# One layer pair on one core: mixing and row inverse DFT of the spectral convolution rewritten

## The chip, the core and the metric

The kernel runs on one core of a Trainium2 chip. The core has TensorE (matrix products, from SBUF into the 8 banks of PSUM), VectorE, ScalarE and GpSimd, a sync engine SP that mostly issues transfers, and 16 DMA engines between DRAM and SBUF. Each engine follows its own instruction stream; semaphores order them. The metric is the device time of one execution in microseconds, lower is better.

## What is computed

Layer 0 normalises x per image in 16 groups of 2 channels, takes a 2-D real DFT of 512 x 512 points for each of 8 images and 32 channels, keeps 32 x 32 modes, multiplies each mode by its own 32 x 32 channel matrix, and transforms back; the result is added to x. Layer 1 normalises again, runs a recurrence down the rows (a convolution of 5 taps along the row, bias, relu, each row added to the next one's input), and adds its result.

```python
def _L0_conv_ref(x, W):            # x (8, 512, 512, 32), W (32, 32, 32, 32)
    xf = jnp.fft.rfft2(x, axes=(1, 2))
    low = xf[:, :modes, :modes, :]
    out_low = jnp.einsum('bxyc,xycd->bxyd', low, W.astype(xf.dtype))
    out_f = jnp.pad(out_low, ...)
    return jnp.fft.irfft2(out_f, s=(h, w), axes=(1, 2))
...
def step(carry, row):              # L1: scan over the 512 rows
    r = jax.nn.relu(conv_row(row + carry) + b)
    return (r, r)
...
x = x + _L0_conv_ref(_gn(x), L0_conv_W)
x = x + _L1_conv_ref(_gn(x), L1_conv_w, L1_conv_b)
```

## The kernel before

All data is float32, for which one product in the program is two weight loads and two products in the trace (1024 products of the mixing are 2048 records of each). There is no scheduler: every engine's order is written out in the kernel, with counting semaphores between engines, and a transfer is issued when its queue's engine comes to it. SBUF is one arena cut by hand, and a region is used again in a later stage as soon as its readers are done. The stages, in order:

- **Forward** (to about 800 us). SP streams x in tiles of 128 rows (L252). TensorE does the row DFT (L408), transposes (L419) and the column DFT (L431), ScalarE (L630) and VectorE (L751) square and sum for the group norm. The modes of each image go to DRAM (`modes_in`) and come back turned, channels on partitions, into XC: `turn_modes`, on GpSimd's queue for images 0 to 6 and on SP's for the last one, behind the 32 transfers of the weights (L264).
- **Statistics.** VectorE reduces the sums (L773), TensorE adds over partitions (L464, L465), VectorE works out the variance, ScalarE takes the root (L642), VectorE scales XC (L811).
- **Mixing** (L480). 1024 products of 32 x 16 by 32 x 32, one for each mode, in 16 steps of 64. A mode's quarter q uses rows and columns 32q of the array. In a step the quarters write four banks, and ScalarE takes a step out with four copies of 16 partitions (L649). The results O go to DRAM as `modes_out` (L273), ordered by ky first and kx second.
- **Reload.** SP loads O back (L291), for the sums of the second norm, and for each pair of images LV (L287), in pieces of 128 bytes, into two buffers. A pair's LV is block diagonal over two images, 128 x 128; GpSimd has written its zeros. VectorE changes signs (L820).
- **Row inverse DFT** (L497). Eight steps, each one pair of images and one half of the 512 rows: 32 products of 128 x 128 by 256 columns, one for each channel d, through four banks. ScalarE copies three of four out (L666), VectorE the fourth (L847), into VS, two buffers of 32 KB a partition, one element of each 128 bytes at a time. SP stores VS to DRAM as `row_spectra` (L303), in groups of 4 rows, so with runs of 512 bytes. Between its copies VectorE works out the image sums (L829 to L835) that give layer 1's norm.
- **Column inverse DFT and layer 1.** For row n TensorE makes y (L525) from a chunk of V (4 rows, `Vc`, four buffers), VectorE adds x (L897, L899, L900) to give x1, TensorE transposes it (L538), ScalarE normalises (L685). Nine rows are made ahead, then 512 steps of the recurrence run in the main loop: convolution (L562), relu (L676), next input (L908), transposes of r (L575), add and store (L922, L328). SP loads x in chunks of 4 rows (L321) and V (L316). Before the first nine rows it issues, in this order: two chunks of V, the store of step 6, x chunk 0, the store of step 7, x chunk 1, and after a wait for all stores the rest. `x1` lies over the buffers VS, `x_in` over LV.

The lines that set the waits around the change:

```python
# SP, L333-L342
for s in range(2):
    sp.wait_ge(v_stored[s], 3 * 32)
load_spectra(0, 0)
load_spectra(1, 1)
store_row_spectra(6)
load_rows(0, 0)
store_row_spectra(7)
load_rows(1, 1)
for s in range(2):
    sp.wait_ge(v_stored[s], 4 * 32)
# ScalarE, L657-L658: a buffer of VS is written again when its store has landed
if n >= 2:
    act.wait_ge(v_stored[n % 2], 32 * (n // 2))
```

## Time and profile before

| | |
|---|---|
| time, median of 3 runs | 3990.07 us (3987.79 to 3994.81) |
| the profiled execution | 3985.97 us, span 3984.3 us |
| TensorE products busy | 3679.7 us, 92% |
| VectorE, ScalarE busy | 2546.7 us (64%), 1930.8 us (48%) |
| chain that ended last | PE 79%, DMA 11%, SP's queue 6%, DVE 2% |
| mean granted clock of TensorE | 0.959 of full speed |
| main loop | from 1167.4 us on, 512 steps |
| VectorE's image sums, L829 to L835 | 15.4 + 9.4 + 17.2 + 1.2 + 9.6 = 52.8 us busy |
| row products L497, ScalarE's copies L666, VectorE's L847 | 139.6 us (512 records), 101.3 us (192), 38.4 us (64) |

The granted clock and the transfer rate over the span, in 40 slices of 99.6 us (a digit is tenths), show the stages:

```
PEclk9999999957879999999999999999999999999999
DMA  9999999947877767676767777777777676767774
GB/s 351 345 348 354 346 358 345 322 55 140 184 196 204 204 199 207 199 208 199 208 199 208 199 207 199 204 200 203 202 201 206 198 208 199 208 200 207 200 207 127
```

Slices 1 to 8 are the forward stage, slice 9 and 10 the mixing and reload, slices 10 to 12 the row inverse DFT, and from the last part of slice 12 the main loop runs. A share of busy time is a mean over all of these and says little of one of them.

### The profile page before, as it was taken

What the parts mean: (1) busy time and instruction counts of PE and PEld (TensorE: products, weight loads), DVE (VectorE), ACT (ScalarE), POOL (GpSimd) and SP (SyncE); (2) the same over time, 40 slices, a digit from 0 to 9 for tenths busy, and PEclk for the clock granted to TensorE, in tenths of its full rate; (3) what the DMA queues carried; (4) which work ended last, traced back from release to release, by engine and by line L of the source; (5) the groups of instructions that cost most, each with busy time, mean ns of one, the idle gap of its engine ahead of it and who ended that gap; (6) DMA issues with size and microseconds to landing.
All of it is one profiled execution on the core that took longest, in us unless ns stands there. A gap on an engine that the chain in (4) does not pass through costs nothing.

```text
span 3984.3 us, 89342 instructions
## 1 busy us (share of the span) xinstructions
PE 3679.7 (92%) x29964; PEld 1878.2 (47%) x29964; DVE 2546.7 (64%) x4789; ACT 1930.8 (48%) x3588; POOL 56.4 (1%) x96
## 2 busy tenths in 40 slices
PE   5888888845759999999999999999999999999998
PEld 1333333335635555555555555555555555555554
DVE  3555555515337777777777777777777777777775
ACT  4555555534524444444444444444444444444444
POOL 1000000000000000000000000000000000000000
PEclk9999999957879999999999999999999999999999
DMA  9999999947877767676767777777777676767774
GB/s 351 345 348 354 346 358 345 322 55 140 184 196 204 204 199 207 199 208 199 208 199 208 199 207 199 204 200 203 202 201 206 198 208 199 208 200 207 200 207 127
DMA packets 1308178, 891.95 MB, mean 224 GB/s; under 512 B 109872, under 2 KB 1223984, under 8 KB 1307824
## 3 DMA queue, kind: packets, MB, share of 16 engines
q1 hardware_dynamic: 1304960, 887.02, 74.8%
q0 software_dynamic: 3120, 3.76, 0.3%
q8 instruction: 45, 0.74, 0.1%
q14 instruction: 53, 0.43, 0.0%
HBM read 584.43 MB, written 306.18 MB: 224 GB/s over the span
## 4 chain that ended last, share of the span: by engine, by line
PE 79%; DMA 11%; SPq 6%; DVE 2%; issue 1%; ACT 0%; ACTq 0%; DVEq 0%
PE ps L562 33%; PE ps L575 13%; PE ps L525 13%; PE ps L538 11%; DMA arena<-in_x_dram 10%; PE ps L408 7%; SPq L252 2%; SPq L287 1%; SPq L303 1%; SPq L321 1%; PE ps L497 1%; SPq L264 1%; PE ps L480 1%; DMA row_spectra<-arena 1%; DVE arena L756 1%
## 5 line engine op out<-in xcount | busy, mean ns | idle before, releaser
L562 PE MATMUL ps<-arena,conv_w 64*64 64x512 f32 x12288 | 1417.2, 588 | 1.6 <-issue 1.0
L676 ACT ACTIVATE arena<-ps,bias 128x512 f32<-128x512 f32 x1024 | 688.0, 687 | 1439.1 <-DVE arena L908 1436.8
L908 DVE SCALAR_TENSOR_TENSOR arena<-ps,neg_bias,arena 128x512 f32<-128x512 f32 x1022 | 720.2, 746 | 639.1 <-PE ps L562 639.1
L562 PEld LDWEIGHTS ps<-arena,conv_w 64*64 64x64 f32 x12288 | 481.4, 132 | 839.5 <-issue 834.6
L685 ACT ACTIVATE arena<-ps,norm 128x512 f32<-128x512 f32 x1024 | 737.0, 774 | 54.3 <-PE ps L538 54.2
L922 DVE TENSOR_TENSOR arena<-ps,arena 128x512 f32<-128x512 f32 x1024 | 654.3, 680 | 3.3 <-PE ps L575 3.3
L575 PEld LDWEIGHTS ps<-tables,arena 128*128 128x128 f32 x4096 | 438.5, 141 | 416.7 <-issue 416.0
L408 PE MATMUL ps<-arena,tables 128*64 128x512 f32 x2048 | 507.4, 648 | 128.3 <-DMA arena<-in_x_dram 128.3
L525 PE MATMUL ps<-arena,tables 64*64 64x512 f32 x4096 | 562.4, 619 | 39.5 <-DVE arena L900 36.8
L630 ACT ACTIVATE arena<-arena 128x512 f32<-128x512 f32 x640 | 409.3, 644 | 353.7 <-DMA arena<-in_x_dram 344.3
L575 PE MATMUL ps<-tables,arena 128*128 128x128 f32 x4096 | 559.5, 280 | 0.4 <-DVE arena L922 0.4
L538 PE MATMUL ps<-tables,arena 128*128 128x128 f32 x4096 | 532.9, 273 | 0.0
L897 DVE TENSOR_TENSOR arena<-ps,arena 128x512 f32<-128x512 f32 x512 | 354.2, 692 | 201.1 <-PE ps L525 165.7
L538 PEld LDWEIGHTS ps<-tables,arena 128*128 128x128 f32 x4096 | 464.7, 141 | 6.7 <-issue 4.9
L408 PEld LDWEIGHTS ps<-arena,tables 128*64 128x64 f32 x2048 | 159.9, 148 | 440.0 <-issue 414.7
L751 DVE SCALAR_TENSOR_TENSOR arena<-arena 128x512 f32<-128x512 f32 x384 | 241.4, 691 | 123.3 <-DMA arena<-in_x_dram 123.1
L756 DVE COPY arena<-ps 128x512 f32<-128x512 f32 x128 | 88.5, 691 | 213.2 <-PE ps L408 213.2
L497 PE MATMUL ps<-tables,arena 128*128 128x256 f32 x512 | 139.6, 436 | 83.5 <-DVE arena L820 36.8
L899 DVE TENSOR_TENSOR arena<-ps,arena 128x256 f32<-128x256 f32 x512 | 212.1, 414 | 0.0
L900 DVE TENSOR_TENSOR arena<-ps,arena 128x256 f32<-128x256 f32 x512 | 212.0, 414 | 0.0
L497 PEld LDWEIGHTS ps<-tables,arena 128*128 128x128 f32 x512 | 125.1, 311 | 98.0 <-DVE arena L820 37.4
L525 PEld LDWEIGHTS ps<-arena,tables 64*64 64x64 f32 x4096 | 107.0, 132 | 130.8 <-issue 130.8
(69 smaller groups left out, 897.9 us busy)
## 6 DMA issues: line engine op xcount, KB each, us to landing
arena<-in_x_dram SPq DMA_DIRECT2D x256, 1024.0 KB, 9.6
arena<-in_x_dram SPq DMA_DIRECT2D x1024, 256.0 KB, 4.5
out_dram<-arena SPq DMA_DIRECT2D x1024, 256.0 KB, 3.5
row_spectra<-arena SPq DMA_DIRECT2D x16, 2048.0 KB, 22.1
arena<-row_spectra SPq DMA_DIRECT2D x128, 256.0 KB, 3.5
arena<-in_L_conv_W_dram SPq DMA_DIRECT2D x32, 128.0 KB, 4.3
arena<-modes_out SPq DMA_DIRECT2D x32, 128.0 KB, 4.2
modes_out<-arena SPq DMA_DIRECT2D x8, 256.0 KB, 6.2
```

Of the source, the lines that this page charges most:

```text
L408: last = nc.tensor.matmul(ps[(2 * i + blk) % 4][64 * half:64 * half + 64, :], dft_h[:, hh, :], tile[i % 2][:, hh, at:at + BANK], start=(hh ...
L497: nc.tensor.matmul(ps[n % 4][:, 0:VH], LV[i % 2][:, :, d], idft_h[:, VH * half:VH * (half + 1)], start=True, stop=True).then_inc(v_done, 1)
L525: ins = nc.tensor.matmul(ps[g][64 * half:64 * half + 64, :], idft_w[rows, at:at + 64], Vc[slot % 4][rows, :], start=True, stop=True)
L538: last = nc.tensor.transpose(ps[2 + k][:, at:at + P], x1[slot][:, g, h, qh, 2 * a:2 * a + 2, :].rearrange("p b n -> p (b n)"), ident)
L562: last = nc.tensor.matmul(ps[4 + g][to:to + 64, :], conv[rows, m, :], moving(g, m)[rows], start=(m == 0), stop=(m == 2))
L575: last = nc.tensor.transpose(bank[:, a, ::order, qh, :], r[g][t_slot % 2][:, at:at + P], ident)
L630: ins = nc.scalar.activation(squares_act[g % 2], flat[:, :, 2 * g:2 * g + 2], ACT.Square, accum_out=sq[:, bass.ds(at, 1)])
L676: nc.scalar.activation(r[g][t_slot % 2], ps[4 + g][:, :], ACT.Relu, bias=bias[:, 0:1]).then_inc(r_done, 1)
L685: nc.scalar.activation(gx[slot % 2][:, pair, k::2], ps[2 + k][:, :].rearrange("p (h n) -> p h n", h=2), ACT.Identity, scale=norm[:, 0, x, ...
L897: nc.vector.tensor_tensor(dst, y, src, ALU.add).then_inc(x1_done, 1)
L908: nc.vector.scalar_tensor_tensor(u[g][:, :, :, 1:P + 1], ps[4 + g][:, :].rearrange("p (a q j) -> p a q j", a=2, q=2), neg_bias[:, 0:1], gx ...
L922: nc.vector.tensor_tensor(dst, bank, v, ALU.add).then_inc(out_done, 1)
```

## The change

It rewrites what stands between the forward stage and the main loop.

- The weights are loaded by kx, in 128 transfers of 32 x 8 x 32 on SP's queue. The last image's `turn_modes` moves to ScalarE's queue. VectorE's reduction of the sums goes ahead of the last image's copies, and the sum over partitions is split in two.
- Mixing takes modes by kx; the four quarters of a step now write one bank (different partitions), four banks take turns, and one copy of 128 partitions takes a step out. `modes_out` is stored by kx.
- LV has a place for all pairs at once and is loaded in 16 transfers with runs of 4 KB, as 64 x 64 blocks with no zeros; O comes in 16 transfers with runs of 128 bytes, behind the first store of row spectra. GpSimd's zeros go.
- The row inverse DFT is cut into 16 units of 64 rows and four images, 128 products of 64 x 64 by 64 columns each, on four 64 x 64 tiles of the array. A turn of 8 channels fills two banks; three turns fit. ScalarE copies 6 of 8 banks of a unit, VectorE 2, 128 x 512 each. VS has five buffers of 16 KB. V in DRAM is grouped by 8 rows, runs of 1 KB; the V buffer for the column DFT holds 8 rows, two of them.
- SP stores units 0 to 13, then loads V and x chunks 0 and 1, stores 14, V, stores 15, x chunks 2 and 3. VectorE waits for stores slot by slot when it first writes x1 over VS.

SP's queue from the weights to the main loop, before (names: the destination tensor, then the source; L303 the stores of row spectra, L321 x, L316 V, L287 and L291 the reload):

```order
L264 DMA arena<-in_L_conv_W_dram 32x32x32 x32
L226 DMA modes_in<-arena 64x1024
L233 DMA arena<-modes_in 32x8x32 x8
L273 DMA modes_out<-arena 16x4096 x8
L287 DMA arena<-modes_out 32x32x32 x8
L291 DMA arena<-modes_out 32x8x1024 x2
L287 DMA arena<-modes_out 32x32x32 x8
L303 DMA row_spectra<-arena 64x64x128 x4
L287 DMA arena<-modes_out 32x32x32 x8
L303 DMA row_spectra<-arena 64x64x128 x4
L287 DMA arena<-modes_out 32x32x32 x8
L303 DMA row_spectra<-arena 64x64x128 x4
```

and now, up to x chunks 2 and 3 (L279 weights, L297 LV, L337 O, L309 stores, L316 V, L321 x):

```order
L279 DMA arena<-in_L_conv_W_dram 32x8x32 x128
L287 DMA modes_out<-arena 16x16x256 x8
L297 DMA arena<-modes_out 32x2x1024 x16
L309 DMA row_spectra<-arena 64x8x256 x4
L337 DMA arena<-modes_out 32x32x32 x16
L309 DMA row_spectra<-arena 64x8x256 x52
L316 DMA arena<-row_spectra 128x1024
L321 DMA arena<-in_x_dram 128x4x128 x16
L309 DMA row_spectra<-arena 64x8x256 x4
L316 DMA arena<-row_spectra 128x1024
L309 DMA row_spectra<-arena 64x8x256 x4
L321 DMA arena<-in_x_dram 128x4x128 x16
```

What moved: the turn-around of the last image has left the queue, all of LV stands ahead of the first store, O behind it, and x and V ahead of the last two units' stores.

ScalarE's stream after its last square, with what each row waits for, now (L228 and L235 are the turn-around, L652 the root, L656 the mixing's copies, L667 those of the row DFT):

```order
L228 DMA modes_in<-arena 64x1024 [waits x_copied]
L235 DMA arena<-modes_in 32x8x32 [waits last_x_stored]
L235 DMA arena<-modes_in 32x8x32 x7
L652 ACT_TABLE_LOAD
L652 ACTIVATE small<-small 128x8 [waits var_ready]
L656 ACTIVATE arena<-ps 128x512 [waits mix_done] x16
L667 ACTIVATE arena<-ps 128x64x8 [waits v_done,o_stored]
```

Before, `ACT_TABLE_LOAD` and the root's `ACTIVATE` stood right behind the last square, with no transfer on this engine.

TensorE's stream at the start of the row inverse DFT, before (four banks in turn, a wait ahead of each product after the first four):

```order
L497 MATMUL ps0<-tables,arena 128x256 [waits lv_signed]
L497 MATMUL ps1<-tables,arena 128x256
L497 MATMUL ps2<-tables,arena 128x256
L497 MATMUL ps3<-tables,arena 128x256
L497 MATMUL ps0<-tables,arena 128x256 [waits v_copied_act]
```

and now (L503, two banks in turn, 32 products a turn, then the next two banks):

```order
L503 MATMUL ps0<-tables,arena 64x64 [waits lv_signed]
L503 MATMUL ps0<-tables,arena 64x64
L503 MATMUL ps1<-tables,arena 64x64 x2
L503 MATMUL ps0<-tables,arena 64x64 x2
L503 MATMUL ps1<-tables,arena 64x64 x2
```

256 products of 128 x 256 have become 2048 of 64 x 64, and the waits stand once a turn.

The diff, cut to its core:

```diff
-    V_DVE = C // 4
-    V_ACT = C - V_DVE
+    VCH = 8
+    VR = 64
+    UNITS = 2 * (H // VR)
+    VSLOTS = 5
...
-    V_dram = nc.dram_tensor("row_spectra", (CHUNKS, G * 64, BG, CH * C), F32, kind="Internal").ap()
+    V_dram = nc.dram_tensor("row_spectra", (H // VCH, G * 64, BG, VCH * C), F32, kind="Internal").ap()
...
-        O = region(96, 32).rearrange("p (b n) -> p b n", b=B)
-        LV = [region(64 + 16 * s, 16).rearrange("p (m d) -> p m d", d=C) for s in range(2)]
-        VH = H // 2
-        VS = [region(32 * s, H // 16).rearrange("p (h d) -> p h d", d=C) for s in range(2)]
+        O = region(64, 32).rearrange("p (b n) -> p b n", b=B)
+        LV = region(96, 32).rearrange("p (i m d) -> p i m d", i=B // 2, m=64)
+        VS = [(region(16 * s, 16) if s < 4 else region(165, 16)).rearrange("p (x h d) -> p x h d", x=2, d=C)
+              for s in range(VSLOTS)]
...
-        Vc = [region(128 + 2 * s, 2) for s in range(4)]
+        Vc = [region(128 + 4 * s, 4).rearrange("p (b k n) -> p b k n", b=BG, k=2) for s in range(2)]
...
+        def v_slot(n):
+            return (n + VSLOTS - 1) % VSLOTS
+        def v_units(slot, n):
+            return len([m for m in range(n) if v_slot(m) == slot])
+        def v_act(n, k):
+            return 6 * n + [2, 3, 5, 6][k]
+        def v_dve(n, k):
+            return 2 * n + [0, 1, 1, 2][k]
...
-            for k in range(8):
+            for kx in range(M):
                 for q in range(4):
-                    src = spec_w[:, 8 * q + k].rearrange("kx c d -> c kx d")
-                    sp.dma_start(spec[32 * q:32 * q + 32, k * 1024:(k + 1) * 1024]
-                                 .rearrange("c (kx d) -> c kx d", d=C), src).then_inc(spec_in[k], 16)
-            turn_modes(sp, B - 1, last_x_stored, 1, last_xc_in)
+                    sp.dma_start(spec[32 * q:32 * q + 32, kx * 256:(kx + 1) * 256].rearrange("c (k d) -> c k d", k=8),
+                                 spec_w[kx, 8 * q:8 * q + 8].rearrange("k c d -> c k d")).then_inc(spec_in[kx // 4], 16)
...
-                    at = 8 * q + 4 * part
-                    sp.dma_start(O_dram[:, at:at + 4].rearrange("r k m d -> r (k m d)"),
-                                 O_part[32 * q:32 * q + 16, 4096 * part:4096 * (part + 1)]).then_inc(o_stored, 16)
+                    src = O_part[32 * q:32 * q + 16, 4096 * part:4096 * (part + 1)].rearrange("r (kx n) -> r kx n", kx=16)
+                    dst = O_dram[:, 16 * part:16 * part + 16, 8 * q:8 * q + 8].rearrange("r kx k d -> r kx (k d)")
+                    sp.dma_start(dst, src).then_inc(o_stored, 16)
...
+            for pp in range(2):
                 for s in range(2):
-                    b = 2 * i + s
-                    src = O_dram[2 * b:2 * b + 2].rearrange("ri ky kx d -> ri kx ky d")
-                    for part in range(2):
-                        for ri in range(2):
+                    for ri in range(2):
+                        src = O_dram.rearrange("(i s ri) kx ky d -> s ri kx i ky d", s=2, ri=2)[s, ri, :, 2 * pp:2 * pp + 2]
+                        for part in range(2):
                             rows = 64 * s + 32 * part
-                            m = 64 * s + 32 * (ri ^ part)
-                            sp.dma_start(LV[i % 2][rows:rows + 32, m:m + 32, :], src[ri]).then_inc(lv_in[i % 2], 16)
-            load_pair(0)
-            for ri in range(2):
-                sp.dma_start(O[32 * ri:32 * ri + 32],
-                             O_dram.rearrange("(b ri) ky kx d -> ri ky b (kx d)", ri=2)[ri]).then_inc(o_in, 16)
-            load_pair(1)
+                            m = 32 * (ri ^ part)
+                            sp.dma_start(LV[rows:rows + 32, 2 * pp:2 * pp + 2, m:m + 32, :], src).then_inc(lv_in[pp], 16)
...
+                hb, pp = divmod(n, 2)
+                slot = v_slot(n)
+                sp.wait_ge(v_copied_act, v_act(n, 3))
+                sp.wait_ge(v_copied_dve, v_dve(n, 3))
+                for x in range(2):
+                    for s in range(2):
+                        g, b = divmod(2 * (2 * pp + x) + s, BG)
+                        rows = 64 * (s ^ x)
+                        dst = V_dram[VR // VCH * hb:VR // VCH * (hb + 1), 64 * g:64 * g + 64, b].rearrange("n k m -> k n m")
+                        sp.dma_start(dst, VS[slot][rows:rows + 64, x].rearrange("k (n h) d -> k n (h d)", h=VCH)
+                                     ).then_inc(v_stored[slot], 16)
...
-            for s in range(2):
-                sp.wait_ge(v_stored[s], 3 * 32)
+            store_row_spectra(0)
+            for ri in range(2):
+                src = O_dram.rearrange("(b ri) kx ky d -> ri b ky kx d", ri=2)[ri]
+                for b in range(B):
+                    sp.dma_start(O[32 * ri:32 * ri + 32, b].rearrange("p (kx d) -> p kx d", d=C), src[b]).then_inc(o_in, 16)
+            for n in range(1, 14):
+                store_row_spectra(n)
+            sp.wait_ge(sums_done, 3)
+            for n in range(2):
+                sp.wait_ge(v_stored[v_slot(n)], 64)
             load_spectra(0, 0)
+            load_rows(0, 0)
+            load_rows(1, 1)
+            store_row_spectra(14)
             load_spectra(1, 1)
-            store_row_spectra(6)
-            load_rows(0, 0)
-            store_row_spectra(7)
-            load_rows(1, 1)
-            for s in range(2):
-                sp.wait_ge(v_stored[s], 4 * 32)
-            for c in range(2, 4):
-                load_spectra(c, c)
-                load_rows(c, c)
-            load_spectra(4, 4)
+            store_row_spectra(15)
+            load_rows(2, 2)
+            load_rows(3, 3)
+            for slot in range(VSLOTS):
+                sp.wait_ge(v_stored[slot], 64 * v_units(slot, UNITS))
...
+                if i == 1:
+                    pe.wait_ge(sums_ready, 1)
+                    nc.tensor.matmul(ps[0][:, 0:16 * B], table("ones"), sumsq[:, :],
+                                     start=True, stop=True).then_inc(sums_done, 1)
...
-                wait(pe, o_copied, e - 1)
-                for kx in range(16):
+                    pe.wait_ge(spec_in[e // 2], 16 * 4 * 4)
+                wait(pe, o_copied, e - 3)
+                for n in range(16):
+                    kx, k = 2 * e + n // 8, n % 8
+                    at = C * (8 * kx + k)
                     for q in range(4):
                         rows = slice(32 * q, 32 * q + 32)
-                        at = BANK * e + C * kx
-                        last = nc.tensor.matmul(ps[4 * (e % 2) + q][32 * q:32 * q + 16, C * kx:C * (kx + 1)],
-                                                XC[rows, :, 16 * e + kx], spec[rows, at:at + C],
+                        last = nc.tensor.matmul(ps[e % 4][32 * q:32 * q + 16, C * n:C * (n + 1)],
+                                                XC[rows, :, M * k + kx], spec[rows, at:at + C],
...
+            def row_idft(n):
+                hb, pp = divmod(n, 2)
+                pe.wait_ge(lv_signed, pp + 1)
+                for k in range(4):
+                    turn = 4 * n + k
+                    if turn >= 3:
+                        m = divmod(turn - 3, 4)
+                        pe.wait_ge(v_copied_act, v_act(*m))
+                        wait(pe, v_copied_dve, v_dve(*m))
+                    for d in range(8):
+                        for x in range(2):
+                            for s in range(2):
+                                to = 64 * (s ^ x)
+                                rows = slice(64 * s, 64 * s + 64)
+                                ins = nc.tensor.matmul(ps[2 * (turn % 3) + x][to:to + 64, VR * d:VR * (d + 1)],
+                                                       LV[rows, 2 * pp + x, :, 8 * k + d],
+                                                       idft_h[rows, VR * hb:VR * (hb + 1)], start=True, stop=True)
+                            if d == 7:
+                                ins.then_inc(v_done, 1)
...
+            turn_modes(act, B - 1, last_x_stored, 1, last_xc_in)
...
+            for e in range(16):
+                act.wait_ge(mix_done, e + 1)
+                nc.scalar.activation(O_part[:, BANK * e:BANK * (e + 1)], ps[e % 4][:, :], ACT.Copy).then_inc(o_copied, 1)
+            def copy_row_spectra(n):
+                slot = v_slot(n)
+                if n >= VSLOTS:
+                    act.wait_ge(v_stored[slot], 64 * v_units(slot, n))
+                for k in range(4):
+                    for x in range(2):
+                        if k % 2 == 1 and x == 1:
+                            continue
+                        act.wait_ge(v_done, 2 * (4 * n + k) + x + 1)
+                        nc.scalar.activation(VS[slot][:, x, :, 8 * k:8 * k + 8],
+                                             ps[2 * ((4 * n + k) % 3) + x][:, :].rearrange("p (d h) -> p h d", d=8),
+                                             ACT.Copy).then_inc(v_copied_act, 1)
...
+                for k in (1, 3):
+                    dve.wait_ge(v_done, 2 * (4 * n + k) + 2)
+                    nc.vector.tensor_copy(VS[slot][:, 1, :, 8 * k:8 * k + 8],
+                                          ps[2 * ((4 * n + k) % 3) + 1][:, :].rearrange("p (d h) -> p h d", d=8)
+                                          ).then_inc(v_copied_dve, 1)
+                    if n >= 2:
+                        next_sums()
+                        if k == 3:
+                            next_sums()
...
+                if q == 0 and g == 0 and isinstance(n, int) and n < 16:
+                    dve.wait_ge(v_stored[slot], 64 * v_units(slot, UNITS))
...
+                if isinstance(t, int) and t == 0 and g == 0:
+                    dve.wait_ge(v_stored[4], 64 * v_units(4, UNITS))
```

## Rows read from the trace of the kernel before

**Rows 1.** Windows, stage by stage; the first row names the columns

```profile
core 0: us, PE busy (x) PEld busy (x) DVE busy (x) ACT busy (x) POOL busy (x), PEclk, DMA share, GB/s
0.00:790.00 790.00, 661.66 (x2752) 240.28 (x2752) 406.33 (x1027) 417.10 (x1281) 49.16 (x92) 0.93 0.95 348
...
824.00:883.00 59.00, 30.27 (x2032) 27.74 (x2020) 0.00 (x0) 37.61 (x64) 0.00 (x0) 0.50 0.16 22
883.00:923.00 40.00, 6.33 (x15) 4.82 (x16) 3.67 (x6) 3.56 (x6) 0.00 (x0) 0.54 0.98 132
923.00:1106.00 183.00, 135.20 (x506) 121.70 (x505) 93.05 (x136) 97.73 (x187) 0.00 (x0) 0.84 0.77 165
1106.00:1167.00 61.00, 21.35 (x112) 8.38 (x112) 12.44 (x29) 7.00 (x10) 0.00 (x0) 0.61 0.87 217
1115.00:1125.00 10.00, 0.00 (x0) 0.00 (x0) 0.35 (x1) 0.00 (x0) 0.00 (x0) 0.50 0.99 272
1167.00:3984.00 2817.00, 2805.99 (x24464) 1466.93 (x24464) 2013.15 (x3557) 1366.29 (x2039) 0.00 (x0) 1.00 0.70 200
```

**Rows 2.** Timeline of the tail: start us, us, engine, line, operation

```profile
779.62 30.91 SPq L264 DMA_DIRECT2D arena<-in_L_conv_W_dram  x32
...
790.01 1.28 ACT L642 ACT_TABLE_LOAD   x1
...
810.17 1.86 DVE L773 TENSOR_REDUCE sumsq<-sq 128x128 f32<-128x1024 f32 x1
...
814.24 4.10 SPq L233 DMA_DIRECT2D arena<-modes_in  x8
```

**Rows 3.** Timeline of the mixing, TensorE and ScalarE

```profile
834.25 2.39 ACT L649 ACTIVATE arena<-ps 16x512 f32 x4 [1.08 <-PE ps L480]
835.56 1.91 PE L480 MATMUL ps<-arena 32*16 32x32 f32 x128 [1.44 <-issue]
...
839.02 1.91 PE L480 MATMUL ps<-arena 32*16 32x32 f32 x128 [1.56 <-issue]
...
860.91 1.91 PE L480 MATMUL ps<-arena 32*16 32x32 f32 x128 [5.83 <-issue]
```

**Rows 4.** DMA view, mixing (826:883), packets, MB, share

```profile
q8 instruction: 15, 0.25, 1.7%
```

**Rows 5.** Timeline of the reload

```profile
893.82 5.79 SPq L287 DMA_DIRECT2D arena<-modes_out  x8
...
920.62 1.39 DVE L820 TENSOR_SCALAR arena<-arena 32x1024 f32<-32x1024 f32 x2 [16.00 <-DMA arena<-modes_out]
...
922.68 2.93 PE L497 MATMUL ps<-tables,arena 128*128 128x256 f32 x6 [12.00 <-DVE arena L847]
```

**Rows 6.** DMA view, 950:960, a store of row spectra; GB/s in 40 slices

```profile
GB/s 182 168 174 180 174 176 178 170 152 135 256 276 246 223 193 176 174 174 186 193 199 184 176 180 174 172 180 172 174 180 172 172 180 174 178 172 174 180 176 172
DMA packets 3595, 1.83 MB, mean 183 GB/s; under 512 B 16, under 2 KB 3595, under 8 KB 3595
...
row_spectra<-arena SPq DMA_DIRECT2D x1, 2048.0 KB, 20.0
```

**Rows 7.** DMA view, 300:324, input to 128 partitions

```profile
GB/s 410 382 410 423 437 410 423 416 423 403 403 375 191 123 232 287 396 403 389 396 389 423 423 430 430 416 389 403 423 430 376 89 68 191 205 266 321 423 437 416
```

**Rows 8.** Timeline of TensorE, follow-up to the first convolution

```profile
1106.23 1.09 PE L525 MATMUL ps<-arena,tables 64*64 64x512 f32 x8 [0.72 <-DVE arena L847]
...
1126.15 1.98 PE L525 MATMUL ps<-arena,tables 64*64 64x512 f32 x8 [18.83 <-DVE arena L900]
...
1129.67 1.99 PE L525 MATMUL ps<-arena,tables 64*64 64x512 f32 x8 [1.54 <-DVE arena L900]
...
1154.96 1.99 PE L525 MATMUL ps<-arena,tables 64*64 64x512 f32 x8 [14.40 <-DVE arena L900]
...
1167.36 3.24 PE L562 MATMUL ps<-arena,conv_w 64*64 64x512 f32 x24 [0.96 <-issue]
```

**Rows 9.** Timeline of TensorE, one main loop step

```profile
3002.48 2.76 PE L562 MATMUL ps<-arena,conv_w 64*64 64x512 f32 x24
```

181 lines of the change are left out of this document (65 added, 116 removed).

## The prediction

> **What bounds the kernel now.** I read the 40 slices of the page first to find the stages, then a table of engine time by stage, then the order of time inside the stages that the change touches, and last the DMA view of single stretches. In [rows 1] the reader is to see three parts. Up to 790 us the input stream sets the pace (348 GB/s, DMA share 0.95). From 1167 us on TensorE is busy 2806 of 2817 us at clock 1.00. Between them lie 377 us in which nothing is full for long: mixing (824 to 883) moves 22 GB/s with TensorE at half clock, the reload (883 to 923) has no compute, and the row inverse DFT (923 to 1106) and its follow-up (1106 to 1167) have a DMA share of 0.77 and 0.87. The loops on both sides keep their instructions (only the load of V is halved in count), so I take both as unchanged: the loop is TensorE's, and fewer, larger loads of V beside it are worth nothing. The whole prediction is when the first convolution starts, 1167.4 us in [rows 8].
>
> **Before the mixing.** The weights come by 128 transfers of the shape 32x8x32 instead of 32 of 32x32x32. Eight transfers of just that shape take 4.10 us to issue [rows 2], 0.51 each, so 128 take 66 us against 30.9: they end at 779.6 + 66 + about 2 = 848. Mixing steps 2g and 2g + 1 need the g-th eighth of them; the last eighth is wanted after 14 of 16 steps, at about 875. Hidden; if issuing were slower than 0.7 us each it would not be. The last image's turn-around moves from SP's to ScalarE's queue; SP was free just in time, so this gains under 0.5 us. But VectorE's 1.86 us sum reduction now goes ahead of the last copies, a product and a mask-and-reduce go between them (about 1 us, an estimate), and the table load of 1.28 us, which lay in idle time at 790, now stands behind ScalarE's eight issues and before the square root that VectorE waits for [rows 2]. Together about 5 us late.
>
> **Mixing.** One step takes 3.46 us from start to start: 1.90 us of products, then 1.4 to 1.6 us in which TensorE waits for nothing that the profile shows; ScalarE's four copies (2.39 us) end before the next step does [rows 3]. In the same stretch 15 instruction packets of 0.25 MB in all arrive [rows 4]; [rows 1] shows 2032 products and 2020 weight loads there, so one 16 KB packet holds some 256 of them, exactly one step. The gap is TensorE's own code arriving, 3.46 us a packet. The change keeps 1024 products in straight code, so the pitch stays and dropping three of four copies is worth only the last one: 2.39 down to about 0.6, 1.8 us.
> Four tiles now write one bank. [rows 9] has the nearest case: 24 convolution records of 512 columns in 2.76 us, in which both row halves write different partitions of one bank. If the halves had to take turns on a bank, the same 24 would need twice as long, and as 24 records of 512 columns they already run four at a time. So I price the shared bank at nothing; bounded above by the array time of 16 x 1.91 us taken four times, 122 us, less the 59 us paid now: +63 us. Below nothing there is no bound to set: the same products, the same pitch of code.
> The Trainium skill (TensorEngine Tiling (Array Packing), Gotcha 1: PSUM Pressure) says that different row tiles cannot access one bank at the same time. By it the mixing would be the +63 us case; the convolution rows speak against it, and the rival is kept below.
>
> **Reload.** Before: the O store, then 4 MB (LV 1, O 2, LV 1) from 893.8 to the second sign change at 920.6 [rows 5]. After: the same 4 MB, all LV in 4 KB pieces, sign changes twice as long (1.4 us more). Bounds: nothing gained, and 4 MB at the 348 GB/s of the input, 12 us instead of 26.8. The destination is again 32 partitions a transfer, so I stay near the row: 3 us less, net 1.5. VectorE still stands at the second sign change with its copies queued behind it, and TensorE runs three turns of banks and then waits for these. First copies then flow at 922.7 + 5 - 1.8 - 1.5 = 924.
>
> **Row inverse DFT, engines.** Removed: 256 products of 128x256 columns, 192 + 64 copies. Added: 2048 products of 64x64, 96 ScalarE and 32 VectorE copies of 128x512. Copies: ScalarE 96 x 0.60 (four L649 copies of 512 columns take 2.39, [rows 3]) = 58 us, VectorE 32 x 0.6 = 19 us and its image sums 53 us (profile table): all below what follows. TensorE: 2048 x 4 = 8192 instructions of straight code are 32 packets; 33 x 3.46 = 114 us, if packets come as fast as in the quiet mixing stretch. The array itself is between 1.90/128 us a record pair (61 us) and four tiles at half clock, where 64 columns take the share 64/512 of what L525 shows cold, 8 records in 1.98 us [rows 8]: 0.031 us a record, 127 us. I take 7.3 us a unit of 512 instructions, 117 us. The wait for O is new: O comes as 16384 pieces of 128 B behind the first unit's store (16 us, half of the weight load's 30.9), so VectorE stands at unit 2 until about 955, and TensorE some 13 us.
> TensorE's own way: 924 + 117 + 13 + 1 = 1055 for the last product.
>
> **Row inverse DFT, stores.** 16 units of 2.1 MB, 33.5 MB as before. Now a store of 2.1 MB takes 20 us to land, two in flight; while one alone is drained the GB/s line in [rows 6] stands at 172 to 180, and at a hand-over between partition halves it jumps to 246 to 276. Input to all 128 partitions reaches 423 to 437 in [rows 7]: half of it, 215, is what one half can bear. Bounds for the new stores (1 KB runs, 64 partitions, a quarter the size, partition halves 0, 64, 64, 0): 183 (the whole window of [rows 6]) if nothing changes, and 270 if the hand-over rate holds always. Longer runs lift the steady part towards, not past, 215 (I take 195), and two hand-overs between halves in a unit instead of one in twice as much data give another 8%: 212 GB/s, 9.9 us a unit, 158 us. Nearer to the low row, as the half stays.
> The Trainium skill (SBUF — State Buffer, Door 1: The DMA port swizzle) says that a range of 64 partitions reaches only 8 of 16 ports. The rows agree, 176 against 430; by it alone the new stores stay under about 217 GB/s.
>
> **Follow-up.** Before, from the last row product TensorE waited 18.8 us for VectorE, which stood (add of y, L897) for x rows that were issued behind the store of unit 6, later 14.4 us for the third chunk [rows 8]. Now two chunks of x and of V (5.25 MB, 19 us at the 272 GB/s of [rows 1]) go ahead of the last two stores, and the buffers of x1 come free slot by slot. What is late next is the third chunk of x (2.1 MB, 8 us) behind the last store; n = 8 needs it.
> Stores' way: 928 (first unit ready) + 158 + 16 (O) + 19 + 8 + 3 (landing, add, first product) = 1132. TensorE's way: 1055 + 9 x 3.5 [rows 8] = 1087. The stores decide. Start moves from 1167.4 to 1132: 35 us less. The profiled execution took 3985.97 us with a span of 3984.3; the median shown is 4.1 above it. 3985.97 - 35 + 4 = **3955 us**.
>
> **Rivals.**
> (B) The store rate stays at 183 GB/s, since the half's share binds and not the run length: 183 us for the stores, start 1157, 10 us less, 3980. For it: the steady 176 is flat. Against: shorter transfers overlap halves more often.
> (C) With four small transfers in the queue both halves are always in use, 270 GB/s: 124 us, start 1098, 69 us less, 3921. Beyond it TensorE's way ends at 1087, 3910: the floor of my range.
> (D) Slower: the code of the row DFT arrives late. In mixing one packet came 5.83 us late in place of 1.44 [rows 3], just while four O stores were draining. In the new stage the stores never cease. If each of 33 packets costs 3.46 + 4.4 = 7.9 us: 924 + 260 + 13 + 1 + 32 = 1230, 63 us more, 4053. It decides from 6.1 us a packet on ((1167.4 - 32 - 14 - 924)/33 = 6.0). Against it: those stores were 16 KB pieces, the new ones 1 KB, so less stands ahead of a packet.
> (E) The shared bank serialises the mixing: 3955 + 63 = 4018; or it and the faster stores cancel.
>
> **Chances.** Likeliest 0.48, own range 3942 to 3968. B 0.17, C 0.20, D 0.10, E 0.05. Range 3908 to 3987: it leaves out D, most of E. What the timing can tell from no change is about 0.2%, 8 us. B falls half into it: within 0.2% 0.10, slower 0.11 (D and part of E), faster 0.79.
>
> **What would show it.** Weights: step starts in mixing still 3.4 us apart and no wait for them. Code: some 32 more instruction packets, and gaps without a releaser between turns of 128 instructions; pitch a unit 7 us when no wait stands. Stores: their median to landing and GB/s from 928 to 1100; ScalarE's and VectorE's first copy of a unit waits for row_spectra from unit 5 on if the stores decide, and for TensorE if not. First convolution at 1132. Wrong would be: mixing steps over 5 us (E), TensorE waiting on "issue" with idle DMA engines (D), no DMA wait at all after the start (C), or a change in the loop's 5.50 us a step, which I exclude.

## The result, and the profile after

The changed kernel takes **4049.45 us** (median of 4 runs, 4039.9 to 4061.9), the kernel before beside it 3989.25 (3987.79 to 3994.81). The ratio is 1.015, 95% interval 1.0119 to 1.0181: 60 us slower, where I had forecast 34 us faster. The profiled execution took 4053.79 us with a span of 4052.2; the spans differ by 67.9 us, and I account for these.

Windows by stage of the changed kernel, to be laid beside [rows 1]. The first row names the columns:

```profile
core 0: us, PE busy (x) PEld busy (x) DVE busy (x) ACT busy (x) POOL busy (x), PEclk, DMA share, GB/s
0.00:790.00 790.00, 654.80 (x2730) 235.91 (x2732) 403.46 (x1021) 412.93 (x1268) 49.13 (x92) 0.93 0.94 347
824.00:883.00 59.00, 27.16 (x1841) 25.07 (x1845) 4.33 (x14) 8.67 (x16) 0.00 (x0) 0.50 0.34 50
883.00:923.00 40.00, 11.29 (x481) 10.97 (x469) 2.85 (x3) 3.96 (x7) 0.00 (x0) 0.54 0.73 133
923.00:1106.00 183.00, 133.34 (x3868) 125.88 (x3865) 83.58 (x106) 51.17 (x92) 0.00 (x0) 0.78 0.83 201
1106.00:1134.00 28.00, 18.08 (x103) 7.07 (x96) 10.67 (x24) 7.33 (x10) 0.00 (x0) 0.73 0.97 269
1134.00:4052.00 2918.00, 2842.97 (x24464) 1490.25 (x24464) 2013.24 (x3558) 1365.82 (x2038) 0.00 (x0) 0.99 0.67 194
```

The follow-up ends at 1134 in place of 1167: the middle gained 33 us. (Counted from the forward stage's last row products, which began 4.6 us later in this execution, at 787.97 against 783.38, it gained 37.) But the main loop, with the same 24464 records of products as in [rows 1], takes 2918 us where it took 2817. Minus 33 and plus 101 is the 68.

The pages of the two kernels, of each the code queue (packets, MB, share) and the convolution's group (line, engine, operation, shapes, count, then busy us, mean ns, and the idle time before them by what ended it). Before:

```profile
q8 instruction: 45, 0.74, 0.1%
```

```profile
L562 PE MATMUL ps<-arena,conv_w 64*64 64x512 f32 x12288 | 1417.2, 588 | 1.6 <-issue 1.0
```

After:

```profile
q8 instruction: 199, 3.26, 0.4%
```

```profile
L570 PE MATMUL ps<-arena,conv_w 64*64 64x512 f32 x12288 | 1451.2, 599 | 68.6 <-issue 68.0
```

The packets went from 45 to 199, and the idle time before the convolutions from 1.6 to 68.6 us, of which "issue" ends 68.0. So TensorE now stands in its loop without waiting for any engine or transfer, while code arrives. Where in the loop? TensorE's timeline of the changed kernel where two iterations (of 16 steps each) of its main loop end, 88 us apart (start us, us, engine, line, operation, count, idle before and what ended it):

```profile
1309.00 1.09 PE L583 MATMUL ps<-tables,arena 128*128 128x128 f32 x8
1309.93 1.04 PE L546 MATMUL ps<-tables,arena 128*128 128x128 f32 x8
1310.90 1.09 PE L533 MATMUL ps<-arena,tables 64*64 64x512 f32 x8
1311.81 2.76 PE L570 MATMUL ps<-arena,conv_w 64*64 64x512 f32 x24
...
1396.93 1.09 PE L583 MATMUL ps<-tables,arena 128*128 128x128 f32 x8
1397.86 1.04 PE L546 MATMUL ps<-tables,arena 128*128 128x128 f32 x8
1398.82 1.09 PE L533 MATMUL ps<-arena,tables 64*64 64x512 f32 x8
1403.54 4.73 PE L570 MATMUL ps<-arena,conv_w 64*64 64x512 f32 x24 [3.62 <-issue]
```

The queues from 1310 to 1397, and from 1397 to 1491:

```profile
q1 hardware_dynamic: 33771, 17.67, 70.9%
...
q1 hardware_dynamic: 34149, 17.87, 65.9%
q8 instruction: 9, 0.15, 0.8%
```

From 1310 to 1397 no code packet comes and the turn of the loop is seamless. Behind the next closing branch (the jump from the loop's end back to its head) TensorE stands 3.62 us, its first convolution takes 4.73 in place of 2.76, and nine packets of 16 KB arrive before 1491. So the stop costs a second time. This window of the same trace holds the slow convolution; its granted clock is 0.59, most of the time the lower level, 1.2 of 2.4 GHz (it was 1.00 from 1390 to 1404, with the stop in the last part, and is 0.99 from 1408 to 1412):

```profile
1404.00:1408.00 4.00, 4.00 (x24) 1.95 (x16) 0.13 (x1) 0.00 (x0) 0.00 (x0) 0.59 0.36 94
```

The times between the closing branches in the same trace show the rhythm: before, all iterations last 87.9 to 88.0 us; after, they alternate between 87.9 to 88.1 and 93.7 to 95.9. 14 iterations at 7.0 us more are 98 of the 101 us; of the 7.0, the stop is 3.6 to 5.6.

### The profile page after: what moved, and what is told of

The parts are those of the page before. It is cut to its first block, busy times and chain, and to the rows that moved or that the text cites. A ratio compares the mean times of both kernels' runs of the same rounds, so it can differ in the third digit from the quotient of the medians.

```text
span 4052.2 us, 96027 instructions
## 1 busy us (share of the span) xinstructions
PE 3710.4 (92%) x33548; PEld 1904.5 (47%) x33548; DVE 2532.9 (63%) x4753; ACT 1855.6 (46%) x3444; POOL 49.1 (1%) x92
## 4 chain that ended last, share of the span: by engine, by line
PE 81%; DMA 11%; issue 4%; SPq 2%; DVE 1%; ACTq 0%; ACT 0%; DVEq 0%
PE ps L570 34%; PE ps L533 13%; PE ps L583 13%; PE ps L546 11%; DMA arena<-in_x_dram 10%; PE ps L409 7%; PE ps L503 3%; SPq L268 2%; PE ps L482 1%; DVE arena L766 1%; DMA arena<-modes_out 0%; SPq L337 0%; PE ps L432 0%; DMA modes_out<-arena 0%; SPq L297 0%
## 5 line engine op out<-in xcount | busy, mean ns | idle before, releaser
L570 PE MATMUL ps<-arena,conv_w 64*64 64x512 f32 x12288 | 1451.2, 599 | 68.6 <-issue 68.0
L570 PEld LDWEIGHTS ps<-arena,conv_w 64*64 64x64 f32 x12288 | 504.2, 134 | 914.4 <-issue 908.2
L583 PEld LDWEIGHTS ps<-tables,arena 128*128 128x128 f32 x4096 | 438.8, 141 | 422.5 <-issue 421.9
L546 PEld LDWEIGHTS ps<-tables,arena 128*128 128x128 f32 x4096 | 464.1, 141 | 6.5 <-issue 4.8
L503 PE MATMUL ps<-tables,arena 64*64 64x64 f32 x4096 | 134.7, 303 | 74.1 <-issue 36.6
L503 PEld LDWEIGHTS ps<-tables,arena 64*64 64x64 f32 x4096 | 130.8, 216 | 78.5 <-issue 48.4
```

The lines of the kernel that those rows point to most:

```text
L503: ins = nc.tensor.matmul(ps[2 * (turn % 3) + x][to:to + 64, VR * d:VR * (d + 1)], LV[rows, 2 * pp + x, :, 8 * k + d], idft_h[rows, VR * hb ...
L546: last = nc.tensor.transpose(ps[2 + k][:, at:at + P], x1[slot][:, g, h, qh, 2 * a:2 * a + 2, :].rearrange("p b n -> p (b n)"), ident)
L570: last = nc.tensor.matmul(ps[4 + g][to:to + 64, :], conv[rows, m, :], moving(g, m)[rows], start=(m == 0), stop=(m == 2))
L583: last = nc.tensor.transpose(bank[:, a, ::order, qh, :], r[g][t_slot % 2][:, at:at + P], ident)
```

## The experiments

The theory: TensorE's code comes in blocks of 256 instructions of 64 B (16 KB, as the mixing showed). The loop's body has 1697 instructions, 6.6 blocks, and was resident in the kernel before. The row inverse DFT put 7220 more instructions ahead of it, which moved its place inside the blocks by 52; at the new place the body no longer stays resident. The rival: the loop is slower by its own data (V loads of 4 KB runs, a moving operand with a stride). The counts of instructions come from the programs, and the traces have as many records from one closing branch to the next (1698 and 1697).

The loop can be told at which slot of a block it shall begin; the loop is then entered by a branch. Four places:

```
-            with pe.Fori(1, H // STEPS - 1) as it:
+            with nc.Fori(1, H // STEPS - 1, engines=..., head_slot={pe.engine: 31}) as it:
```

> The changed kernel with one edit: TensorE's main loop is made to begin at instruction slot 31 of a 256-instruction code block, about where the kernel before has it, in place of slot 83 or so, where 7220 more instructions ahead of it have pushed it. Theory (the loop's place in the code blocks costs the 100 us): TensorE's code packets fall from 199 to below 90, the idle time that issue ends before the convolution's products from 69 us to below 10, the loop takes 2817 us as before, and the time is 3945 to 3960 us. Rival (the loop is slower by its data: V loads in runs of 4 KB, or the strided moving operand of the column DFT, or the transfers beside it): 199 packets may fall, but the time stays at 4040 to 4060 us.

Measured: 3955.8 us, ratio to before 0.9918 (0.99 to 0.9936), 73 code packets. The rival on the data falls.

> The kernel before with one edit: TensorE's main loop begins at slot 83 of a code block, where I infer it to lie in the changed kernel, in place of about 31. Theory (placement): the loop gains 150 code packets and about 100 us, time 4080 to 4100 us. Rival (data of the changed loop): no change, 3990 us. If neither, my slots are off, since they rest on a preamble of 28 instructions that I only inferred.

Measured: 3988.7 us, ratio 1.0002. Not slow, so the slot that I had inferred was off: the code ahead of the program's own is 55 instructions long and not 28, by my count. The changed kernel's loop then begins at about slot 110 and touches eight blocks, the one before at 58 and touches seven. These two slots stay inferred.

> The changed kernel with the main loop of TensorE at slot 0: the 1697 instructions end at slot 161 of the seventh block. Theory (what costs is the end of the loop close to a block's end, within 50 instructions): the end is 95 instructions away, so as fast as slot 31, 3945 to 3960 us. Rival within the theory (any place but that of the kernel before is slow): about 4050 us. Rival (data): 4050 us.

Measured: 3950.9 us, ratio 0.9918 (0.9893 to 0.9943). As expected.

> The changed kernel with the main loop of TensorE at slot 200: its body touches eight code blocks in place of seven and ends at slot 105 of the eighth. Theory (a loop stays resident only while its blocks and the one fetched ahead fit): worse than the changed kernel as it is, code packets in every iteration and not in every second, so 200 us over the fastest placement, about 4150 us. Rival (only the end's distance to the next block counts): as fast as slot 31, 3950 us. Rival (data): 4050 us.

Measured: 4162.6 us, ratio 1.0432 (1.041 to 1.0454), 334 packets, and iterations of 93.9 to 96.0 us from the second on. Of the three readings only "eight blocks are too many" had this number (4150).

Next the kernel before at slot 110, and a hint that names the closing branch at the loop's head.

> The kernel before, with TensorE's main loop at slot 110 of a code block: its 1698 instructions then end at slot 16 of the eighth block instead of slot 245 of the seventh (slot 83, which cost nothing). Theory (a loop body that touches eight blocks does not stay resident): about 150 more code packets and 100 us more, 4080 to 4100 us. The changed kernel lies near here if its preamble is 55 instructions and not 28. Rival (only the changed kernel's own code or data makes the loop slow): no change, 3990 us.

Measured: 4045.2 us, ratio 1.0136 (1.0113 to 1.016), 108 packets. The loss appears in the kernel before, but half of what I expected: 7 of 30 iterations are slow, the second, the fourth and then every fifth. (Two expectations below call this every fourth.)

```
+            with nc.Fori(1, H // STEPS - 1, engines=..., hint_back_edge=True) as it:
```

> The changed kernel, its main loop of TensorE left where it is, with a hint for the closing branch at the loop's head (one instruction more an iteration). If the cost is only the stop of 4 to 5 us behind the back branch, in which the first block is fetched anew, the hint fetches it early and 14 to 15 slow iterations lose most of their 6.7 us: 3960 to 3990 us. If the whole refetch of the loop's blocks costs, about 4050 us with some 200 code packets. If the hint itself drives a resident block out, slower than 4050 us.

Measured: 3947.7 us, ratio 0.9887 (0.9869 to 0.9904), and better than I thought: no packet in any iteration, all of them 87.9 to 88.0 us. The hint does not hide the refetch, it ends it. (It adds one instruction to the body, 1698 in place of 1697.)

Is it the eighth block? Slots 94, 100 and 110 on the changed kernel, and the hint at slot 200:

> The changed kernel with TensorE's main loop at slot 100: 1697 instructions end at slot 5 of the eighth block; slot 94 would be the last with seven blocks. Theory (what counts is whether the body touches an eighth block): slow iterations of 94 to 96 us appear, every second to every fourth as in the two kernels at natural place and at slot 110, 8 to 15 of them, so 50 to 100 us over the 3951 us of slot 0: 4000 to 4050 us. Rival (only a body that reaches well into the eighth block is refetched): no slow iteration, 3945 to 3960 us.

> The changed kernel with TensorE's main loop at slot 94: 1697 instructions end on slot 254 of the seventh block, six slots lower than the run at slot 100 that took 4150 us. Theory (an eighth block is what costs): no slow iteration, 3945 to 3960 us. Rival (a body that ends near a boundary already has the next block fetched ahead, as two blocks are fetched beyond a crossing): slow iterations as at slot 100, 4050 to 4150 us.

> The changed kernel with the main loop at slot 110, where I now infer its natural place to be. If the place decides all: every second iteration slow as in the changed kernel, 199 packets or so, 4040 to 4060 us. If what decides how many iterations are slow is what lies before the loop in the fetched blocks: another count of slow iterations, as slot 100 had all of them slow and the kernel before at slot 110 every fourth; 4000 to 4150 us.

> The changed kernel with the main loop at slot 200 and the hint for its closing branch. Without the hint every iteration took 95.5 us in place of 87.9 and the whole 4163 us. If the hint keeps an eight-block loop resident, as it did at the natural place (no packet in any iteration): 3945 to 3960 us, below 80 packets. If it only fetches the head early: the packets stay at 7 to 9 an iteration, over 300 in all, but the stop of 4 to 5 us behind the branch goes, so iterations of about 90 us and 4000 to 4030 us. If it does nothing here: 4160 us.

| main loop of TensorE | blocks touched | code packets | slow iterations behind the first | ratio to before |
|---|---|---|---|---|
| changed, slots 0, 31, 94 | 7 | 74, 73, 74 | none | 0.9918, 0.9918, 0.9909 |
| before, slot 83 | 7 | 45 | none | 1.0002 |
| changed, slot 100 | 8 | 335 | 29 | 1.0401 (1.0383 to 1.0419) |
| changed, slot 200 | 8 | 334 | 29 | 1.0432 |
| before, slot 110 | 8 | 108 | 7 | 1.0136 |
| changed, slot 110 | 8 | 74 | none | 0.9933 (0.9914 to 0.9952) |
| changed, slot 200, hint | 8 | 73 | none | 0.9878 (0.9862 to 0.9893) |

Between slots 94 and 100 lie six instructions, an eighth block, and 196 us (3954.3 and 4150.3). At slot 100 all 29 iterations are slow, where I had expected 8 to 15. But slot 110 refutes the simple rule and lies outside both of my ranges: the changed kernel is fast there (3958.5). A body in seven blocks was never slow here; one in eight was slow in every iteration, in every second, in every fifth or in none. What decides among these I don't know. And since a fixed slot adds a branch into the loop, these runs did not yet show that the plain shift by the code ahead was to blame. Two runs shift the loop with neither slot nor hint:

```
+            for _ in range(320):        (before: 104)
+                pe.wait_ge(conv_in, 16 * 20)
             pe.wait_ge(conv_in, 16 * 20)
             steps(0)
```

> The changed kernel with 160 more TensorE instructions (waits that are long satisfied, two in one instruction) ahead of the main loop's first straight-line part, and nothing else: the loop has no fixed slot and no hint. If the code ahead of the loop makes it slow only by shifting it, another shift can make it fast: with the natural place near slot 110 it comes to about slot 14, a body of seven blocks, no slow iteration, and about 3950 us (some 3 us for the waits themselves). Rival (the changed code or data makes the loop slow, and the fixed slots helped by the branch into the loop): still slow iterations, about 4050 us.

Measured: 3962.1 us, ratio 0.9929 (0.9911 to 0.9946), no slow iteration; 12 us over my 3950.

> The kernel before with 52 more TensorE instructions of the same kind ahead of the main loop, so that by count the loop begins in the same slot of a block as in the changed kernel. Theory (the shift alone): the loss of the changed kernel appears in the kernel before, every second iteration slow or about so, 4050 to 4095 us. Rival (it needs something of the changed kernel): 3990 us.

Measured: 4085.5 us, ratio 1.0257 (1.0224 to 1.029). The page of this kernel, which is the kernel before with 52 satisfied instructions more, its code queue and its convolutions:

```profile
q8 instruction: 162, 2.65, 0.3%
```

```profile
L562 PE MATMUL ps<-arena,conv_w 64*64 64x512 f32 x12288 | 1447.3, 598 | 63.3 <-issue 62.7
```

Its iterations alternate, from the fifth on, between 88.1 and 93.8 to 95.8 us, 13 of them slow. The changed kernel's loss is here without the change: 95 us for 52 instructions that do nothing. And 160 of them take it away from the changed kernel. That the loop's place made it slow is shown; why eight blocks fail in some places only, and at slot 110 in one kernel and not in the other, is open.

**The middle.** It gained about what I forecast, but did it gain it by my reasons? The changed kernel's timeline of the row inverse DFT, TensorE alone:

```profile
828.95 3.71 PE L482 MATMUL ps<-arena 32*16 32x32 f32 x261 [13.07 <-DVE arena L821]
834.16 1.91 PE L482 MATMUL ps<-arena 32*16 32x32 f32 x128 [1.51 <-issue]
...
886.13 1.90 PE L482 MATMUL ps<-arena 32*16 32x32 f32 x126 [1.83 <-issue]
914.92 8.22 PE L503 MATMUL ps<-tables,arena 64*64 64x64 f32 x256 [26.89 <-DVE arena L830]
925.91 12.31 PE L503 MATMUL ps<-tables,arena 64*64 64x64 f32 x383 [2.77 <-DVE arena L872]
...
958.46 4.18 PE L503 MATMUL ps<-tables,arena 64*64 64x64 f32 x124 [7.73 <-DVE arena L872]
...
1098.99 1.46 PE L503 MATMUL ps<-tables,arena 64*64 64x64 f32 x36 [0.44 <-issue]
```

Its waits from 923 to 1106 (who waited for whom: us in total, times, longest):

```profile
ACT arena L667 <- PE ps L503: 127.5, 61, 9.9
DVE arena L872 <- PE ps L503: 78.6, 27, 6.8
PEld ps L503 <- issue: 48.4, 23, 7.8
PE ps L503 <- issue: 36.6, 19, 3.6
DVE arena L839 <- DMA arena<-modes_out: 13.2, 1, 13.2
```

Its DMA view of 960 to 1060:

```profile
q8 instruction: 18, 0.29, 1.1%
...
row_spectra<-arena SPq DMA_DIRECT2D x40, 512.0 KB, 8.2
```

No copy ever waits for a store of row spectra: all wait for TensorE, and of the 50 us that TensorE is idle here 36.6 are ended by "issue", its code. 18 packets in 100 us are one in 5.6 us; in the mixing before, one came in 3.46 [rows 3, 4]. Two kernels (both with the main loop at slot 0) ask whether the stores slow the packets and whether they would decide without them.

```
-            for n in range(14):
-                row_idft(n)
+            row_idft(0, 0); row_idft(0, 1)
+            with nc.Fori(1, 7, engines=..., head_slot={pe.engine: 0}) as hb:
+                row_idft(hb, 0); row_idft(hb, 1)      (table slice copied to a fixed place by GpSimd)
```

> The changed kernel with the main loop at slot 0 and the row inverse DFT of units 2 to 13 as a loop of TensorE over pairs of units (about 1050 instructions, 5 code blocks); GpSimd copies each unit's 64x64 table slice to a fixed place. The 3072 products are the same. Theory (TensorE's code sets the pace of this stage: packets 5.4 us apart, 4.2 us of products in each): some 19 fewer packets, unit pitch from 10.6 to about 8.5 us, the last row product 20 to 25 us earlier, first convolution about 1110 us, time 3925 to 3935 us. Rival (the stores decide, as I forecast, at 9.9 us a unit): packets fall but the pitch stays at 10 us or more, time 3945 to 3955 us, as with the main loop's slot alone.

Measured: 3939.4 us, ratio 0.986 (0.9832 to 0.9889; the slot alone had 0.9918). Windows 966 to 1046 of the changed kernel, then of this one:

```profile
966.00:1046.00 80.00, 59.33 (x1824) 57.71 (x1819) 45.31 (x41) 23.55 (x42) 0.00 (x0) 0.80 0.83 208
```

```profile
966.00:1046.00 80.00, 78.10 (x2491) 77.52 (x2490) 64.51 (x59) 31.97 (x57) 2.36 (x10) 0.95 0.95 250
```

Its timeline inside the loop:

```profile
984.79 65.47 PE L513 MATMUL ps<-hslice,arena 64*64 64x64 f32 x2085
```

With its code resident TensorE is busy 78 of 80 us. A pair of units takes 16.0 us, 8.0 a unit. The stores bring the transfers to 250 GB/s, and still nobody waits for them. From the products that flow (928.5; 925.9 in the changed kernel) to the last one (1078.0; 1100.5) it takes 149.5 us in place of 174.6, the 25 us that I expected. The time lies 4 us above my 3925 to 3935 and below the rival's 3945; the first convolution starts at 1116.0, behind 7.4 us that "issue" ends (4.5 in the changed kernel).

```
-  V_dram[..., 64 * g:64 * g + 64, b]     VS[slot][rows:rows + 64, x]
+  V_dram[..., 64 * g:64 * g + 8, b]      VS[slot][rows:rows + 8, x]      (V loads read x instead)
```

> The changed kernel with the main loop at slot 0; each V store writes 8 of its 64 partitions and the V loads read the input x in their place, so the inverse DFT works on other data and 29 MB of stores are gone. If TensorE's code is slow because the store traffic delays its packets: packet pitch in the row DFT falls from 5.4 to 4.2 us (the time of the products), last row product some 30 us earlier, time near 3920 us. If the traffic has nothing to do with it: pitch stays 5.4 us, the last row product at 1100 us, and time 3940 to 3950 us. If the stores decide by themselves: also 3920 us or less, but then the first kernel with TensorE in a loop stays at 3950.

The kernel leaves out 7/8 of each store, so its result is another. Measured: 3902.1 us, ratio 0.9776 (0.9755 to 0.9797), 18 us below my 3920. Its timeline:

```profile
953.16 84.39 PE L503 MATMUL ps<-tables,arena 64*64 64x64 f32 x2688 [4.54 <-DVE arena L872]
...
1039.41 16.49 PE L503 MATMUL ps<-tables,arena 64*64 64x64 f32 x512
...
1082.98 3.24 PE L570 MATMUL ps<-arena,conv_w 64*64 64x512 f32 x24 [0.96 <-issue]
```

The code queue from 960 to 1040:

```profile
q8 instruction: 20, 0.33, 1.5%
```

The code is as straight as in the changed kernel, yet no gap is left: 2688 records in 84.39 us, 4.0 us for 128, 20 packets in 80 us, the last row product at 1056. Here the products themselves set the pace, 8.0 us a unit as with the code resident. Straight code alone is no brake for products of this size; it is one while other transfers fill the DMA engines. That is shown from both sides.

The mixing, with half of its products left out (main loop at slot 0; its result is another):

```
-                    for q in range(4):
+                    for q in range(2):
```

> The changed kernel with the main loop at slot 0 and half of the mixing's products left out (channel rows 64 to 127), so 128 TensorE instructions a step in place of 256; copies and weights are the same. Theory (the step's pitch is the code's, 3.46 us a packet): steps 1.7 to 1.9 us apart where the weights are there, with a stop every second step, mixing about 25 us shorter unless the weight transfers (end at 858 us) hold it; 3925 to 3935 us. Rival (the pitch is the round trip product, copy, next product): steps stay 3.4 us apart, 3950 us.

Measured: 3927.6 us, ratio 0.9836 (0.9818 to 0.9854). Its mixing, TensorE's timeline:

```profile
825.78 24.19 PE L482 MATMUL ps<-arena 32*16 32x32 f32 x878
853.75 3.60 PE L482 MATMUL ps<-arena 32*16 32x32 f32 x128 [3.78 <-DMA arena<-in_L_conv_W_dram]
```

Copies follow each other 1.71 us apart, so the round trip does not hold 3.4. With two of the four row groups the products themselves fill that time, so the run rules out the copies and does not by itself separate code from array. The changed kernel's own first row does: its first two steps, 261 records of all four row groups, run through in 3.71 us without a stop. A full step too takes the array under 1.9 us, and the rest of the pitch is time that "issue" ends. The mixing lasts 32 us here in place of 59.

Last, the versions that should be fastest: the row loop with VectorE's image sums from unit 3 on (`if n >= 2` to `if n >= 3`), and that with the hint on the main loop in place of the slot.

> The kernel with the row inverse DFT in a TensorE loop, and VectorE's image sums begin one unit later (unit 3 in place of 2), since O lands too late for unit 2 and VectorE's copies stand behind that wait, and TensorE behind them (7 to 10 us). Theory: that stop falls by the 8 us of a unit, so 3928 to 3935 us. Rival (the time is given back later: the stores or the code of the follow-up decide): no change, about 3939 us. This should be the fastest version, 1.3 to 1.5% below the kernel before.

> The fastest kernel so far (row inverse DFT in a TensorE loop, sums a unit later, 3929 us) with the branch hint on the main loop in place of its fixed slot 0; by my count its natural place then is slot 97, a body of eight blocks. Theory (the hint keeps it resident, and the 5 us that the first iteration lost after a fixed slot, 92.8 us in place of 87.9, are not paid): 3922 to 3930 us, no slow iteration. Rival (the hint works only where the head did not move): above 4000 us.

Measured: 3929.5 us, ratio 0.9836 (0.9822 to 0.9849), and 3928.4 us, ratio 0.9851 (0.9835 to 0.9866). Both beat both kernels, by 61 to 65 us the one before and by some 120 the changed one. Between the two, and against the row loop alone, the intervals overlap. In the first of the two VectorE's wait for O did go (9.6 us in the row loop alone, 1.0 here), but from the products that flow to the last one it still takes 145.4 us (927.1 to 1072.5) where the row loop alone took 149.5, so of 8 us at most 4 arrived.

## Why the prediction was wrong, step by step

**The step that failed** is the one I gave half a sentence: "The loops on both sides keep their instructions (only the load of V is halved in count), so I take both as unchanged", and "a change in the loop's 5.50 us a step, which I exclude". The instructions are the same; their place is not. I had 7168 more row-DFT instructions in my own sum (8192 for 1024), priced them where they stand, and never asked what lies behind them. That sum alone would not have shown the harm: 7168 are 28 whole blocks, and the shift of 52 comes from the other 52 of the 7220. The packet count of 45 against a loop of 1698 instructions run 30 times also said that the body was resident, a state that can be lost. It cost 101 us; with the loop resident the changed kernel takes 3948 to 3958 us.

**Weights**: 76 us of issuing, 0.595 each, and not 66; they end at 858 in place of 848, and no step of the mixing waits. **Tail**: mixing starts at 828.95 against 823.56, which looks like my 5 us but is not: 4.6 of the 5.4 were there before, when the forward stage's last products began (787.97 and 783.38). The change costs 0.8 us here; the hit is luck. **Mixing**: forecast to keep its pitch and to be 1.8 us shorter by the copies. From the third on its steps start 3.9 to 4.3 us apart while the weights arrive, all but one 3.3 to 3.7 behind them. It takes 59.1 us where it took 56.9, so up to its last copy nothing is gained. **Shared bank**: a step's products take 1.90 to 1.91 us as in [rows 3]. The mixing's rows bear the convolution's out and contradict the rule of the Trainium skill (TensorEngine Tiling (Array Packing), Gotcha 1: PSUM Pressure) that I had weighed: four row groups write one bank at no price. **First copies**: flow from 925.9, forecast 924. **O**: VectorE waits 13.2 us, TensorE 7.7 of it, forecast 13.

**Row DFT, TensorE's way**: forecast to end at 1055, measured 1100. Two terms are too small. The products alone take 8.0 us a unit, as both kernels without code waits show, and not 7.3: 11 us. And the packet, 3.46 us taken from a stretch with 22 GB/s of other traffic [rows 1], takes 5.6 beside the stores: the 36.6 us that "issue" ends. The wait for O gives 5 of this back, and the start was 2 later. I had late code as rival D at 7.9 us a packet and weighed the single late packet of [rows 3] as an exception; it was the nearest row for a stretch full of transfers. The run with small stores ends at 1056, next to my 1055, but with 8.0 us a unit and 4.5 us of waiting for O where I had 7.3 and 13: that agreement is luck too.

**Row DFT, stores**: "The stores decide" is wrong. They were forecast at 212 GB/s and move 250 in the row loop, between this and the 270 of rival C, with a DMA share of 0.95 and nobody waiting; TensorE's code decided instead. At 250 GB/s the 33.5 MB take 134 us (an estimate) where I had 158. Two errors of opposite sign, 45 us too little for TensorE and some 24 too much for the stores, gave 1132 for the 1134.65 measured. That hit is no proof of its reasons. The Trainium skill (SBUF — State Buffer, Door 1: The DMA port swizzle) gives half the ports to a range of 64 partitions; the row of one large store agreed with 176, but the limit of 217 that I drew from it for the new stores did not hold: 250 were measured. Runs of 1 KB for 512 bytes, stores of 512 KB for 2 MB and the alternating halves came together, and no run separates them. **Follow-up**: 34 us from the last row product to the first convolution, 4.5 of them ended by "issue"; by TensorE's way I had 32.

## What to carry to other kernels

Whatever adds or removes code ahead of a large loop moves the loop in its code blocks; count the blocks its body touches, and put a hint on the closing branch when they come near eight. It made this loop fast in all three places where its body touches eight blocks by my count, at no cost that shows. Look for it in the profile by two lines: the number of instruction packets, and idle time before the loop's first product that only "issue" ends. And take the price of straight code from a stretch with the same DMA traffic.

## What the runs showed of the hardware

- A TensorE loop of 1697 instructions is resident in seven code blocks (no packet in 29 iterations) and may be refetched in eight, with 9 packets and mostly 5.8 to 8 us more an iteration. Of these, 3.5 to 5.6 are a stop right behind the closing branch.
- The stop lowers the clock: behind 3.62 us without work the granted clock was 0.59 in the next 4 us (1.00 before the stop, 0.99 in the 4 us after), and the first convolution took 4.73 us in place of 2.76.
- The Trainium skill (Runtime: NRT & Kernel Launch, Instruction fetch mechanics) has two statements on this: crossing a block boundary is "mostly hidden", and a taken branch whose target is not in the current window of two pages forces a fetch before execution goes on. The stop behind the branch agrees with the second, but not the window of two: a body of 6.6 blocks ran 29 iterations without a packet, and the window that the runs show is near eight blocks. The first holds in the run with small stores (4.0 us for a block's products, no gap) and not beside full stores (5.6 us a packet, 36.6 us of gaps).
- What decides whether an eight-block body is refetched always (slots 100, 200), every second time (the changed kernel), every fifth or never (slot 110 of the two kernels) stays open.
- With a fixed slot and no hint the first iteration took 90.5 to 93.0 us in seven runs, 2.6 to 5 more than those behind it, and 87.9 to 89.2 in the other five (87.9 in the kernel before at slot 83 and in the run with small stores, whose loop is at slot 0). With the hint no first or later iteration took more than 88.0.
- Stores of 512 KB with runs of 1 KB to alternating partition halves moved 250 GB/s over 80 us, where one store of 2 MB with runs of 512 bytes held 172 to 180 [rows 6].
